# The second routing placed inside the last MLP's stage, pair by pair, in quarters of its steps

### What is the reference?

```python
    def _L1_attn_ref(query, ...):          # its last part is an MLP
        ...
        h = out @ W1.T                     # 256 -> 1024
        h = h * jax.nn.sigmoid(h)
        return h @ W2.T                    # 1024 -> 256
    def _L1_ffn_ref(x, Wg, bg, W1, b1, W2, b2):    # 6 experts, top 2
        gate_logits = jnp.einsum('bsd,de->bse', x, Wg) + bg
        topk_w, topk_idx = jax.lax.top_k(gate_logits, TOP_K)
        topk_w = jax.nn.softmax(topk_w, axis=-1)
        ...
    h = h + _L1_attn_ref(_layernorm(h, axis=-1), ...)
    h = h + _L1_ffn_ref(_layernorm(h, axis=-1), ...)
```

### Which lines change?

The stages "mlp" and dispatch 1 become one stage, perceptron_and_dispatch. Its step is a quarter of a block: two parts m of the up and down products. Events of pair p are placed by d = t - 8p - 8, t the number of the quarter. ao is read from SBUF (the stage before loaded it by DMA into x_now), ScalarE makes the Silu twice (high part and full), the Silu's cast by VectorE is gone, the softmax weights of all pairs are made once at the end, and two buffers of rows are in use instead of three. The gate's and rank's results lie in unused parts of the banks of the down product. The diff, cut:

```diff
+def perceptron_and_dispatch(nc, sb, ps, sem, c, h, ao, B, packed, w_gate, b_gate, table):
...
+    QUARTERS = 4 * B + 13
+    STATS_AT, SPREAD_AT, NORMALIZE_AT, TURN_AT = {-3: 0, 0: 1}, 0, {2: 0, 3: 1}, {4: 0, 5: 1}
+    GATE_AT, ROWS_AT, ROUTE_AT, RANK_AT, SEND_AT = 6, {6: 0, 7: 1}, {7: 0, 8: 1, 9: 2}, 10, {11: 0, 12: 1}
...
+        def _(pool):
...
+            def root(p):
+                pool.wait_ge(var_ready, p + 1)
+                pool.tensor_tensor(rstd[:], var_eps[:], minus_half[:], ALU.pow).then_inc(rstd_ready, 1)
+            def send(p, tiles):
+                pool.wait_ge(xs_ready, p + 1)
+                pool.wait_ge(slots_ready, p + 1)
+                for i in tiles:
+                    for k in range(K):
+                        pool.indirect_dma_start(table.x_rows, ...).then_inc(scattered[p % BUFS], 16)
+            root(0)
+            root(1)
+            for p in range(N):
+                send(p, range(T))
+                if p + 2 < N:
+                    root(p + 2)
+            for p in range(N - BUFS, N):
+                pool.wait_ge(*sent(p))
...
+        def _(pe):
...
+            turn_heads(0, range(NT))
+            for t in range(QUARTERS):
+                n, q = divmod(t, 4)
+                now = {d: p for p, d in pairs(t)}
+                rows = [(now[d], i) for d in TURN_AT if d in now for i in half(TURN_AT[d])]
+                if n < B:
+                    up(n, 2 * q)
+                    up(n, 2 * q + 1)
+                    if n + 1 < B:
+                        turn_heads(n + 1, mlp_turns.get(q, ()))
+                if rows:
+                    turn_row(*rows[0])
+                if t > 0 and t <= 4 * B:
+                    down(*divmod(2 * t - 2, HC))
+                if rows:
+                    turn_row(*rows[1])
+                if t > 0 and t <= 4 * B:
+                    down(*divmod(2 * t - 1, HC))
+                if rows:
+                    turn_row(*rows[2])
+                if GATE_AT in now:
...
+                    gate(now[GATE_AT])
+                if RANK_AT in now:
+                    rank(now[RANK_AT])
...
+            def activate(n, m):
+                if HC * n + m >= 2:
+                    act.wait_ge(g_low, HC * n + m - 1)
+                act.wait_ge(up_filled, HC * n + m + 1)
+                act.activation(g_hi[m % 4][:, 0:SP1], up_ps[m % 2][:, 0:SP1], ACT.Silu)
+                act.activation(g[m % 2][:, 0:SP1], up_ps[m % 2][:, 0:SP1], ACT.Silu).then_inc(act_done, 1)
...
+            def cut(n, m):
+                dve.wait_ge(act_done, HC * n + m + 1)
+                dve.tensor_tensor(g_lo[m % 4][:], g[m % 2][:], g_hi[m % 4][:].bitcast(F32), ALU.subtract).then_inc(g_low, 1)
...
+            def spread(p):
+                if p > 0:
+                    dve.wait_ge(xn_ready, T * p)
+                for i in range(T):
+                    dve.wait_ge(stats_done, T * p + i + 1)
+                    dve.bn_aggr(mean_var[:, i, :], stats[:, i, :]).then_inc(aggr_done, 1)
+                dve.wait_ge(aggr_done, T * (p + 1))
+                dve.tensor_scalar(var_eps[:], mean_var[:, :, 1], EPS, None, ALU.add).then_inc(var_ready, 1)
+            def normalize(p, part):
+                dve.wait_ge(rstd_ready, p + 1)
+                if p >= BUFS and part == 0:
+                    dve.wait_ge(*sent(p - BUFS))
...
+            for t in range(QUARTERS):
+                n, q = divmod(t, 4)
+                if n < B:
+                    cut(n, 2 * q)
+                    cut(n, 2 * q + 1)
+                    if n + 1 < B:
+                        low(n + 1, mlp_turns.get(q, ()))
+                if q == 0 and 0 < n <= B:
+                    take(n - 1)
+                for p, d in pairs(t):
+                    if d in STATS_AT:
+                        measure(p, STATS_AT[d])
+                    if d == SPREAD_AT:
+                        spread(p)
+                    if d in NORMALIZE_AT:
+                        normalize(p, NORMALIZE_AT[d])
+                    if d in ROUTE_AT:
+                        route(p, ROUTE_AT[d])
+                    if d in SEND_AT:
+                        send(p, SEND_AT[d])
...
-            stage(feed_forward, "mlp", c, B, 8, "once", ACT.Silu, 1.0, m_w, None, TokenRows(ao), False, h)
-        stage(dispatch, 1, c, h, None, B, None, w_g, b_g, top)
+            stage(perceptron_and_dispatch, c, h, ao, B, m_w, w_g, b_g, top)
```

More of the change, by code:

```diff
@@ L1382, in _, with pairs, half, sent @@
                 table.plan(dve, before, total_ready, gate_ps, ks, js, plan_step)
+def perceptron_and_dispatch(nc, sb, ps, sem, c, h, ao, B, packed, w_gate, b_gate, table):
+    L = "_p"
+    HC = 8
+    W = HC * 512
+    E = table.experts
+    K = 2
+    BATCHES = 2
+    T, N = NT * BATCHES, B // BATCHES
+    BUFS = 2
+    xt_hi, xt_lo = ([sb(f"{n}{i}" + L, [P, 2, SP1], F32R) for i in range(2)] for n in ("xt_hi", "xt_lo"))
+    raw = sb("raw" + L, [P, W], F32)
+    w_hi, w_lo = (sb(n + L, [P, HC, 512], F32R) for n in ("w_hi", "w_lo"))
+    g = [sb(f"g{i}" + L, [P, SP1], F32) for i in range(2)]
+    g_hi, g_lo = ([sb(f"{n}{i}" + L, [P, SP1], F32R) for i in range(4)] for n in ("g_hi", "g_lo"))
+    xn = [sb(f"xn{i}" + L, [TT, T, table.width], F32) for i in range(BUFS)]
+    xs = [sb(f"xs{i}" + L, [TT, T, table.width], F32) for i in range(BUFS)]
+    rows_of = [xn, xs]
+    xt = sb("xt" + L, [P, 2, T * TT], F32)
+    g_w, bias = sb("g_w" + L, [P, 2, E], F32), sb("bias" + L, [TT, E], F32)
+    upto, ones = sb("upto" + L, [TT, TT], F32), sb("ones" + L, [TT, TT], F32)
+    order = sb("order" + L, [TT, T, E], F32)
+    logits, masked, equal, ranks, picked, both = (
+        sb(n + L, [TT, T, E], F32) for n in ("logits", "masked", "equal", "ranks", "picked", "both"))
+    hot = [sb(f"hot{k}" + L, [TT, T, E], F32) for k in range(K)]
+    best, first, place = ([sb(f"{n}{k}" + L, [TT, T], F32) for k in range(K)] for n in ("best", "first", "place"))
+    before = sb("before" + L, [TT, T + 1, E], F32)
+    slot = [[sb(f"slot{i}{k}" + L, [TT, T], I32) for k in range(K)] for i in range(BUFS)]
+    stats, mean_var = sb("stats" + L, [TT, T, 6], F32), sb("mean_var" + L, [TT, T, 2], F32)
+    var_eps, rstd, minus_half = (sb(n + L, [TT, T], F32) for n in ("var_eps", "rstd", "minus_half"))
+    shift, expo, denominator, share = (sb(n + L, [TT, T * N], F32) for n in ("shift", "expo", "denominator", "share"))
+    home = sb("home" + L, [TT, K, T * N], F32)
+    ks, js = sb("ks" + L, [TT, E, B], F32), sb("js" + L, [TT, E, table.blocks], F32)
+    turn_ps = [ps(f"turn_ps{i}" + L, [P, 512], F32) for i in range(2)]
+    up_ps = [ps(f"up_ps{i}" + L, [P, 512], F32) for i in range(2)]
+    y_ps = [[ps(f"y_ps{i}{k}" + L, [P, 512], F32) for k in range(2)] for i in range(2)]
+    gate_ps, rank_ps = (y_ps[i][1][0:TT, 256:256 + T * E] for i in range(2))
+    raw_loaded, w_high, w_low, pads_zeroed = (sem(n + L) for n in ("raw_loaded", "w_high", "w_low", "pads_zeroed"))
+    turned, xt_high, xt_low, taken = (sem(n + L) for n in ("turned", "xt_high", "xt_low", "taken"))
+    up_filled, act_done, g_low = (sem(n + L) for n in ("up_filled", "act_done", "g_low"))
+    down_done, y_taken = sem("down_done" + L), sem("y_taken" + L)
+    loaded, made, cleared, half_set = (sem(n + L) for n in ("loaded", "made", "cleared", "half_set"))
+    stats_done, aggr_done, var_ready, rstd_ready, xn_ready = (
+        sem(n + L) for n in ("stats_done", "aggr_done", "var_ready", "rstd_ready", "xn_ready"))
+    gate_filled, gate_taken, rank_filled, rank_taken = (
+        sem(n + L) for n in ("gate_filled", "gate_taken", "rank_filled", "rank_taken"))
+    step, hot_ready, shift_ready, exp_done = (sem(n + L) for n in ("step", "hot_ready", "shift_ready", "exp_done"))
+    xs_ready, slots_ready = sem("xs_ready" + L), sem("slots_ready" + L)
+    scattered = [sem(f"scattered{i}" + L) for i in range(BUFS)]
+    total_ready, plan_step = sem("total_ready" + L), sem("plan_step" + L)
+    MADE = 7
+    QUARTERS = 4 * B + 13
+    STATS_AT, SPREAD_AT, NORMALIZE_AT, TURN_AT = {-3: 0, 0: 1}, 0, {2: 0, 3: 1}, {4: 0, 5: 1}
+    GATE_AT, ROWS_AT, ROUTE_AT, RANK_AT, SEND_AT = 6, {6: 0, 7: 1}, {7: 0, 8: 1, 9: 2}, 10, {11: 0, 12: 1}
+    mlp_turns = {HC // 2 - 2: (0, 1), HC // 2 - 1: (2,)}
+    def pairs(t):
+        return [(p, t - 8 * p - 8) for p in range(N)]
+    def half(k):
+        return range(NT * k, NT * k + NT)
+    turns = [("M", 0, i) for i in range(NT)]
+    for t in range(QUARTERS):
+        if t // 4 + 1 < B:
+            turns += [("M", t // 4 + 1, i) for i in mlp_turns.get(t % 4, ())]
+        for p, d in pairs(t):
+            if d in TURN_AT:
+                turns += [("X", p, i) for i in half(TURN_AT[d])]
+    turn_of = {event: k for k, event in enumerate(turns)}
+    def sent(p):
+        return scattered[p % BUFS], 16 * T * K * (p // BUFS + 1)
+    with nc.Block() as block:
+        @block.sync
+        def _(sp):
+            sp.dma_start(raw[:], packed[0, :, 0:W]).then_inc(raw_loaded, 16)
```

(266 more changed lines are left out.)

### Where does the old version spend its time?

How to read it: one execution, slowest core, us unless ns; L and a number is a source line. 1 busy time by engine, 2 the same in 40 slices (tenths; PEclk the granted TensorE clock), 3 DMA queues, 4 the chain that set the end, 5 groups by cost and what they waited for, 6 DMA issues and landing times. The chain is left out here.

```text
span 2871.6 us, 59666 instructions
## 1 busy us (share of the span) xinstructions
PE 2351.5 (82%) x18764; PEld 2048.8 (71%) x18764; DVE 1692.1 (59%) x4823; ACT 1422.1 (50%) x3333; POOL 635.4 (22%) x593
## 2 busy tenths in 40 slices
PE   6848999999988299958999899996999843399990
PEld 6736777777767299957777777774999733399990
DVE  6655656666548355555666665562555565378775
ACT  4427777777734244424655655553222221377770
POOL 0000000000006433331211221220000078354441
PEclk9969999999988599977988988897999855699995
DMA  5420000000003333312221122122000022477767
GB/s 166 122 73 3 1 1 1 1 1 1 1 7 96 106 119 111 105 27 60 62 62 61 58 60 63 59 59 78 20 19 24 1 61 66 132 214 222 215 191 241
DMA packets 157890, 213.35 MB, mean 74 GB/s; under 512 B 53095, under 2 KB 130683, under 8 KB 151932
## 3 DMA queue, kind: packets, MB, share of 16 engines
q1 hardware_dynamic: 63790, 136.33, 15.2%
q0 software_dynamic: 53856, 35.43, 5.2%
q10 hardware_dynamic: 40174, 40.72, 4.5%
HBM read 118.92 MB, written 86.11 MB: 71 GB/s over the span
## 5 line engine op out<-in xcount | busy, mean ns | idle before, releaser
L933 DVE TENSOR_REDUCE neg_max_a<-work_a 111x2 f32<-111x444 f32 (+2 forms) x896 | 419.5, 522 | 200.8 <-PE work_a L618 197.6
L793 ACT ACTIVATE probs_a<-score_t_a 111x446 f32<-111x446 f32 (+2 forms) x768 | 350.1, 525 | 113.0 <-PE score_t_a L650 111.5
L618 PE MATMUL work_a<-k_t_a,q_t_a 128*111 128x444 f32 (+2 forms) x896 | 325.6, 444 | 0.1
L650 PE MATMUL score_t_a<-q_t_a,k_t_a 128*111 128x112 f32 (+3 forms) x1536 | 325.1, 324 | 0.0
L647 PE MATMUL score_t_a<-mask_t_a,ident_bf 111*128 111x224 bf16 (+3 forms) x1024 | 255.8, 294 | 55.1 <-DMA q_t_a<-max_rows_a 24.4
L283 POOL TENSOR_TENSOR ln_rstd_a<-ln_var_eps_a,ln_minus_half_a 111x3 f32<-111x3 f32 x32 | 27.8, 870 | 1060.7 <-DVE ln_var_eps_a L272 1060.7
L613 PE MATMUL work_a<-mask_s_a,ident_bf 111*128 111x444 bf16 (+3 forms) x896 | 257.3, 301 | 3.2 <-DVE neg_max_a L933 0.8
L650 PEld LDWEIGHTS score_t_a<-q_t_a,k_t_a 128*111 128x111 f32 x1536 | 252.5, 201 | 7.3
L1668 PE MATMUL y_ps_e<-w_hi_e,g_hi_e 128*111 128x256 f32 x828 | 239.4, 289 | 0.8 <-DVE g_lo_e L1771 0.8
L1668 PE MATMUL y_ps_e<-w_lo_e,g_hi_e 128*111 128x256 f32 x828 | 232.6, 281 | 0.0
L1668 PE MATMUL y_ps_e<-w_hi_e,g_lo_e 128*111 128x256 f32 x828 | 232.5, 281 | 0.0
(11 more groups left out here) (263 smaller groups left out, 6227.9 us busy)
## 6 DMA issues: line engine op xcount, KB each, us to landing
raw_e<-in_e_w_dram SPq DMA_DIRECT2D x37, 1026.0 KB
top_x_rows<-switch_zeros ACTq DMA_DIRECT2D x16, 2117.2 KB
img<-in_x_dram SPq DMA_DIRECT2D x48, 384.0 KB, 3.4
raw_e<-in_f_w_dram SPq DMA_DIRECT2D x8, 2052.0 KB
x_now_e<-top_x_rows SPq DMA_DIRECT2D x37, 289.1 KB
y_c<-top_y_rows SPq DMA_DIRECT2D x32, 288.0 KB
switch_x_rows<-switch_zeros SPq DMA_DIRECT2D x1, 5328.0 KB
switch_y_rows<-xs_d SPq DMA_DIRECT2D x8, 666.0 KB
```

What stands on the lines that cost most here:

```text
L618: pe.matmul(both[0:TT], q_t[:, u, TT * i:TT * i + TT], k_t[:, first:first + w, K0[i]:K0[i] + NK[i]], start=False, stop=True, skip_group_ch ...
L650: got = pe.matmul(bank[0:TT, at:at + NQ[j]], k_t[:, key(u, w), TT * j:TT * j + TT], q_t[:, u, TT * j:TT * j + NQ[j]], start=False, stop=(a ...
L793: act.activation(probs[p % 3][:, k, 0:n], score_bank(p, k)[0:TT, 0:n], ACT.Exp, scale=SCALE)\
L933: dve.tensor_reduce(neg_max[g][:, i, at_pair, which[0]:which[0] + w], src[0:TT, 0:w * NK[i]].rearrange("p (h k) -> p h k", h=w), AX.X, ALU ...
```

### How long did it take before?

| | |
|---|---|
| time, median of 3 | 2869.6 us (2854.11 to 2871.59) |
| the profiled execution | 2873.31 us, span 2871.6 us, clock 0.877 |
| PE busy | 2351.5 us (82%) x18764 |
| DVE busy | 1692.1 us (59%) x4823 |
| ACT busy | 1422.1 us (50%) x3333 |
| POOL busy | 635.4 us (22%) x593 |

### What was predicted before the run?

TensorE was taken to bound the MLP and GpSimd the routing behind it. 138 us removed, less 28 us of TensorE work and 8 us of stalls, gave 102 us less: 2769 us, range 2740 to 2802.

### What happened to the run time?

Change in run time: -3.5%.

The changed kernel takes 2766.9 us (2763.83 to 2770.11, 4 runs) against 2869.86 us: 103 us less, ratio 0.9652, 95% interval 0.9621 to 0.9683. The profiled execution took 2770.11 us, span 2768.3 us.

The account below looks back on a forecast made before the run.

Parts of the forecast that it names:

- What lies behind the MLP, 195 us before and 57 us after: From the MLP's end to the last write: pair 6's slots, two pairs' writes and their landing stay, 138 us go.
- GpSimd keeps up with a pair: Under the MLP, a pair's eight quarters last 32.5 us against 21.3 us of GpSimd's writes, so GpSimd does not bound.
- TensorE's price for the routing's transposes, gate and rank products, 28 us: In the MLP, twelve transposes, twelve gate products and two rank products cost likely 4 us a pair, 28 us for seven.
- 8 us of stalls by VectorE: In the MLP, one quarter holds over 6 us of VectorE steps where a quarter has 4.3; 8 us added.
- The slower side: the root behind twelve writes, 2900 us: Root p+2 after pair p's twelve writes delays normalization, stalling TensorE up to 20 us in seven pairs; slower: 0.02.

### Why was the prediction right, and which of its steps were not?

The prediction gave 2769 us (2740 to 2802) and the kernel took 2766.9. Its sum, 138 - 28 - 8 = 102 us off 2869.6, gives 2768. The main cause: 142 us of routing that stood behind the MLP now run under it, on engines that had room there, and TensorE, which bounds the MLP, pays 33.7 us for it. With the new MLP alone and the old routing stage behind it the kernel took 2869.5 us, the time of before, so nothing else in the change carries the 103 us. That TensorE pays for whatever it is given was tried too: with the gate products made twice, the MLP grew by 24.2 us. The two stages themselves became 109.6 us shorter in the profiled executions; the rest of the kernel varies by up to 26 us from one execution to the next.

- **What lies behind the MLP, 195 us before and 57 us after.** From the last down product to the last write's end it was 194.4 us and is 52.4 us: 142 us gone where 138 were forecast. Pair 6's first write starts 12.8 us after the MLP (15 forecast). The landing of the writes (2 us, an estimate) was counted in the 57 us and not in the 195; it is in neither measured number, so the forecast to hold against the 52.4 us is 55. The time from the last write to the next stage is the same in both (6.4 and 6.3 us).
- **GpSimd keeps up with a pair, 32.5 us of MLP against 21.3 us of writes.** It does: by the roots of pairs 1 to 6 a pair takes 36.7 to 38.3 us, GpSimd needs about 22, and under the MLP it idles 14 us before each pair's writes. Nearly every write keeps GpSimd 1.35 us and is followed by 0.30 us, whether TensorE and VectorE are idle or full. The Trainium skill, page "DMA: Bandwidth & Descriptors", section "SWDGE vs HWDGE vs iDMA", says that for DMAs issued from GpSimd a core of that engine runs code to compute the descriptors. The trace agrees in that the engine is busy for 1.35 us with each write.
- **TensorE's price for the routing's transposes, gate and rank products, 28 us.** With each pair's run of gate instructions split in two, so that the clock no longer fell behind it, the MLP took 294.2 us against 266.8 us with no routing in it: 27.4 us. The total was right, its largest term by luck: the sum took the gate as twelve products of a pair at 0.19 us; they are 24 instructions, and at full clock 0.095 us each, 2.27 us a pair. The count was half and the price, taken from a stage at half clock, double. With the gate doubled the MLP grew by 24.2 us, so these instructions are paid and not absorbed.
- **8 us of stalls by VectorE.** This step failed. The quarter with over 6 us of VectorE's steps was there (VectorE worked 8.7 us without a pause) and cost TensorE nothing: from 2020 us to the MLP's end TensorE has no idle time, and with the cast given back to VectorE (29.8 us busy of 40 and not 24) the MLP was still 300.6 us. The sum had looked at one quarter alone. By the order of its queue TensorE takes a low part only after the next quarter's up products, and the stretch behind the full one is light (2.4 us of 4.6); that this slack is the reason is read from the code and the rows and was not tried by itself. In place of the stalls stood the clock: behind four of the seven gate runs it fell to half for some 3 us, which cost 6.4 us in all by the MLP's time without these falls, which no term of the sum named. That the number came out near is chance.
- **The slower side: the root behind twelve writes, 2900 us.** GpSimd takes the root of pair p+2 after all twelve writes of pair p, and the danger named was that it comes too late there. It did not. GpSimd had begun to wait 0.3 to 2.7 us before it, because the variance that it needs was not ready sooner. The danger lay in the other order: with the root between six and six writes GpSimd idled 11 to 13 us in mid-pair, the last six writes landed late, and with two buffers the normalization waited 60 us for them in all; the kernel took 2820.4 us. With a third buffer added to that order the kernel took 2764.4 us, and the two stages were within 2.8 us of the changed kernel's. So the twelve-in-a-row order is what lets two buffers do.

### What carries over to other kernels?

In this kernel the work moved under a stage bound by one engine gave back all of its time that fitted there (142 of 201 us) and cost what it put on that engine (27.4 us) and what it did to that engine's clock (6.4 us). Price the first part at the clock of the stage it goes to, and count instructions, not products. Before an in-order engine takes its next instruction, ask whether its input exists yet: a wait placed in the middle of a batch holds back the rest of the batch and every buffer that the batch has to free. A full quarter of a second engine was no stall here, where its neighbours are light and the bound engine reads the result a step later; sum over the slack, not over one slot.

### What did the runs show of the hardware?

- TensorE's clock fell from full to half (2.4 to 1.2 GHz, spacing of the same product 0.15 and then 0.28 us) with TensorE busy without a gap, right behind a run of 24 instructions of 6 columns that lasted 2.27 us, in four of seven cases, and so in each of three kernels, at pairs that differed; in seven of seven with 48 of them; in none of seven with twelve and twelve and other products between. Each fall cost 1.6 to 1.7 us with 24. The Trainium skill, page "TensorE: Matmul & The Clock Gate", section "What's actually happening", has the gate set by "how busy the PE has been recently" and gives idleness as the condition of the lower state; here no idle time shows ahead of the fall, so in these cases a run of very narrow products did not keep the clock up, though the profile calls the engine busy. Why it fell at some pairs and not at others stays open.
- The root (111x6, a power) took 1.9 to 2.0 us on GpSimd under the MLP and 1.35 us behind it; with the high part cast by VectorE in place of ScalarE's second Silu it took 1.34 to 1.38 us under the MLP too. It is off the path, and why the two go together is open.
